# A recommendation tower on one core: layer 3 as a column for all tiles but the last, and K loaded in 21 transfers that follow the gathers

### What is the reference?

```python
e = jnp.stack([tbl_0[ids[:, 0]], ..., tbl_31[ids[:, 31]]], axis=1)      # 1024 x 32 x 64
z = jnp.sum(x, axis=-1)
outer = jnp.einsum('bpd,pde,bpe->bp', xi, kernels, xj)                  # 1024 x 496
h = jnp.concatenate([z, outer, dense_ctx], axis=1)                      # 1024 x 544
h = jnp.maximum(h @ W_top1 + b_top1, 0.0)                               # 544 -> 512
h = jnp.maximum(h @ W_top2 + b_top2, 0.0)                               # 512 -> 256
y = h @ W_top3                                                          # 256 -> 1
```

### What was edited?

K comes in 11 transfers of one unit and 10 of two units, where it came in transfers of 1, 2, 4, 4, 5, 8 and 7 units. Three transfers start at once; the others wait in groups: two transfers behind batch 0, three each behind batches 1, 2 and 3 (the last three of two units each), two behind each of batches 4, 5 and 6, and one behind batch 7. The load of w1 has no wait of its own any more and stands behind the last K transfer in the queue. Layer 3 of tiles 0 to 6 has the 128 samples as the stationary operand and the single column of `w3` as the moving one, so its result is a column on 128 partitions; ScalarE copies a 128x1 column, and the store writes it from 128 partitions. Tile 7 keeps the row.

```diff
-K_CHUNKS = [1, 2, 4, 4, 5, 8, 7]
-K_CHUNK_AFTER = {2: 0, 3: 1, 5: 3}
+K_CHUNKS = [1] * 11 + [2] * 10
+K_CHUNK_AFTER = {3: 0, 5: 1, 8: 2, 11: 3, 14: 4, 16: 5, 18: 6, 20: 7}
...
-        y_out = sb("y_out", [1, SAMPLES], f32)
+        y_out = sb("y_out", [1, ROWS], f32)
+        y_col = sb("y_col", [128, LAST], f32)
...
                 sp.dma_start(k_sb[:, cols], K[:, cols]).then_inc(k_in[c], 16)
                 u += n
-            gathers_in(sp, 0, 5)
             sp.dma_start(w1[:, :, :], W1.rearrange("p (k n) -> p k n", k=BLOCKS)).then_inc(w1_in, 16)
...
-                sp.dma_start(out_v[t:t + 1, :], y_out[:, t * ROWS:(t + 1) * ROWS]).then_inc(out_done, 16)
+                if t < LAST:
+                    sp.dma_start(out[t * ROWS:(t + 1) * ROWS, :], y_col[:, t:t + 1]).then_inc(out_done, 16)
+                else:
+                    sp.dma_start(out_v[t:t + 1, :], y_out[:, :]).then_inc(out_done, 16)
...
+            def layer3_column():
+
+                for j in range(H2 // 128):
+                    last = nc.tensor.matmul(bank[:, 2 * ROWS:2 * ROWS + 1], h2_t[:, j, :], w3[:, j:j + 1],
+                                            start=j == 0, stop=j == H2 // 128 - 1)
+                return last
...
                     if t:
-                        layer3()
+                        layer3_column()
...
-                    last = layer3()
+                    last = layer3() if t == LAST else layer3_column()
...
-                return nc.scalar.activation(y_out[:, t * ROWS:(t + 1) * ROWS], bank[0:1, 2 * ROWS:3 * ROWS], ACT.Copy)
+                if t < LAST:
+                    return nc.scalar.activation(y_col[:, t:t + 1], bank[:, 2 * ROWS:2 * ROWS + 1], ACT.Copy)
+                return nc.scalar.activation(y_out[:, :], bank[0:1, 2 * ROWS:3 * ROWS], ACT.Copy)
```

### Where does the old version spend its time?

The page is one execution under the profiler, slowest core; times in us unless marked ns, Lnnn a source line. Parts: engine busy times, 40 slices in busy tenths (PEclk is TensorE's granted clock), DMA queues, the critical chain, the costliest instruction groups (busy, mean ns, idle before and its releaser), DMA issues.

```text
span 410.4 us, 13221 instructions
## 1 busy us (share of the span) xinstructions
PE 377.9 (92%) x4685; PEld 282.0 (69%) x4685; DVE 342.3 (83%) x363; ACT 349.5 (85%) x2715; POOL 267.9 (65%) x287
## 2 busy tenths in 40 slices
PE   0267998999998999999999999999999999999997
PEld 0135666678866787568868787767778787777766
DVE  0149998988999888997889999799989999888982
ACT  0129996998899988999889998889899998899982
POOL 5777777777777777777776677778787875023000
PEclk9999999999999999999999999999999999999999
DMA  3777411111111111111111011111111110000000
GB/s 103 275 290 289 151 29 30 28 28 27 29 30 28 28 27 30 29 28 29 28 31 28 12 25 24 26 27 22 28 21 30 23 25 18 2 4 0 2 2 2
DMA packets 12051, 19.41 MB, mean 47 GB/s; under 512 B 6729, under 2 KB 6737, under 8 KB 11218
## 3 DMA queue, kind: packets, MB, share of 16 engines
q0 software_dynamic: 8192, 8.40, 10.4%
q1 hardware_dynamic: 3794, 10.17, 7.0%
HBM read 18.55 MB, written 0.00 MB: 45 GB/s over the span
## 4 chain that ended last, share of the span: by engine, by line
PE 77%; ACT 10%; POOL 4%; DVE 4%; issue 3%; DMA 2%; DVEq 0%
PE y L542 27%; PE y L530 21%; PE acc L562 11%; ACT prod L785 9%; PE bank L580 8%; POOL x L471 4%; PE bank L587 3%; DVE prod L741 2%; PE acc L573 2%; PE y L511 2%; DMA x<-in_tbl_dram,ids_sb 1%; DVE prod_t L720 1%; PE bank L594 1%; PE y L580 1%; ACT xt L798 1%
## 5 line engine op out<-in xcount | busy, mean ns | idle before, releaser
L785 ACT ACTIVATE prod<-prod 128x64 f32<-128x64 f32 x1316 | 314.2, 242 | 4.7 <-DVE prod L741 4.7
L471 POOL DMA_INDIRECT x<-in_tbl_dram,ids_sb x256 | 242.5, 947 | 77.1 <-issue 74.0
L785 ACT ACTIVATION_READ_ACCUMULATOR prod<-prod 128x1 f32 x1316 | 248.0, 188 | 0.0
L741 DVE TENSOR_TENSOR prod<-y,x 128x1024 f32<-128x1024 f32 x112 | 133.9, 1216 | 40.7 <-PE y L542 40.2
L542 PE MATMUL y<-k_sb,xt 64*128 64x512 f32 (+3 forms) x1088 | 149.0, 405 | 3.9 <-ACT xt L798 2.1
L720 DVE TENSOR_TENSOR prod_t<-y,xt 128x1024 f32<-128x1024 f32 x112 | 134.7, 1216 | 13.7 <-PE y L530 13.3
L530 PEld LDWEIGHTS y<-xt,k_sb 64*128 64x128 f32 x1792 | 109.3, 188 | 25.9 <-issue 9.9
L530 PE MATMUL y<-xt,k_sb 64*128 64x128 f32 x1792 | 118.6, 277 | 4.6 <-ACT xt L798 1.9
L542 PEld LDWEIGHTS y<-k_sb,xt 64*128 64x128 f32 x1088 | 80.7, 189 | 35.0 <-issue 15.7
L701 DVE TENSOR_REDUCE h_in<-prod 128x2 f32<-128x128 f32 (+14 forms) x108 | 61.6, 583 | 0.1
L454 POOL TENSOR_TENSOR prod<-prod 128x512 f32<-128x512 f32 (+10 forms) x25 | 24.6, 986 | 48.2 <-DVE prod L741 47.0
(11 more groups left out here) (40 smaller groups left out, 61.5 us busy)
## 6 DMA issues: line engine op xcount, KB each, us to landing
x<-in_tbl_dram,ids_sb POOLq DMA_INDIRECT x256, 2.4
k_sb<-in_L_rec_kernels_dram SPq DMA_DIRECT2D x2, 1024.0 KB, 4.8
k_sb<-in_L_rec_kernels_dram SPq DMA_DIRECT2D x1, 2048.0 KB, 7.7
k_sb<-in_L_rec_kernels_dram SPq DMA_DIRECT2D x1, 1792.0 KB
k_sb<-in_L_rec_kernels_dram SPq DMA_DIRECT2D x1, 1280.0 KB, 8.1
w<-in_W_top_dram SPq DMA_DIRECT2D x1, 1280.0 KB
k_sb<-in_L_rec_kernels_dram SPq DMA_DIRECT2D x1, 512.0 KB, 4.4
w<-in_W_top_dram SPq DMA_DIRECT2D x1, 512.0 KB
```

Of the source, the lines that this page charges most:

```text
L471: nc.gpsimd.indirect_dma_start(x[:, t % X_SLOTS, f * DIM:(f + 1) * DIM], None, tables[f], bass.IndirectOffsetOnAxis(ap=ids_sb[:, t, f:f + ...
L741: done = nc.vector.tensor_tensor(made.rearrange("b (n c) -> b n c", n=times), ys[:, :].rearrange("b (n c) -> b n c", n=times), other.to_br ...
L785: done = nc.scalar.activation(cols, cols, ACT.Copy, accum_out=h_in[:, t % 2, at:at + 1])
```

### What were the times without the change?

| | before |
|---|---|
| profiled execution: its own time / its span | 412.25 us / 410.4 us |
| busy over the span: PE, ACT, DVE, POOL | 92%, 85%, 83%, 65% |
| PE busy from 0 to 10, 10 to 20, 20 to 30, 30 to 40, 40 to 50 us | 0.16, 2.87, 5.60, 7.73, 9.86 us |
| DVE busy in the same stretches | 0.39, 1.22, 3.38, 10.00, 9.95 us |
| ACT busy in the same stretches | 0.00, 2.05, 1.95, 9.82, 10.00 us |
| DMA traffic in the same stretches | 105, 261, 286, 287, 196 GB/s |
| PE busy from 80 to 120 us | 39.63 us |
| PE's waits up to 70 us for gathered rows (L511) | 20.4 us in 4 waits |
| the seven K transfers (L422) are issued | between 1.25 and 25.48 us |
| SyncE's wait ahead of the load of w1 (L425) | 12.4 us |
| ACT's copy of a row of layer 3 (L811), 1x128 | 249 to 266 ns |
| granted TensorE clock | 1.00 in every stretch |

### What was expected?

The prediction took the waits through the gathers to bound tile 0 while K loads, and a nearly full TensorE after some 55 us. It summed 412.6 - 2.5 (K loads) - 0.5 (layer 3) = 409.6 us, range 408.6 to 411.6.

### Faster or slower?

Change in run time: -0.29%.

The changed kernel takes 411.28 us (median of 20 executions, 410.11 to 413.02) beside 412.53 us before (412.29 to 412.92): ratio 0.9971, 95% interval 0.9962 to 0.9980. It is 1.25 us faster; 3 us were forecast. Its times scatter over 2.9 us, where those of the kernel before scatter over 0.6 us. In the whole document medians are over all executions, and a ratio leaves out those that took over 1.5% more than the fastest one of the same kernel.

A forecast was written before the change was run, and what follows sets the result against it.

The forecast's parts named there:

- Batches 1 to 3, forecast: Tile 0: with 0.75 MB of K behind batch 1, batch 2 turns 3.2 us sooner, batch 3's copy moves 2.7 us.
- "Batch 4 keeps up": Tile 0: 1.6 MB of K behind batch 3 ends near 30.7 us, batch 4's copy wanted near 31; perhaps 0.2 us lost.
- The rival named beside the forecast: Tile 0: any K traffic slows gathers, batch 4 at 33.3 us; layer 3 costs 0.1 us more per tile; 413.3 us; slower 0.07.
- Layer 3, forecast 0.5 us: Six middle tiles: the column saves 0.1 us each, ScalarE's copy a few hundredths shorter; 0.5 us in all.
- The forecast of 2.5 us for the loads of K: Tile 0: 2.7 us from batch 3's earlier copy, less 0.2 us at batch 4; later K comes well ahead of use.

The follow-up runs named there:

- the two changed kernels: Kernel before with only K's loads changed, layer 3 a row: the 21 transfers, 411.45 us; those with less K behind batches 3 and 4, 410.45 us.

### Why was the prediction wrong?

Two words first. A batch is four gathers of tile 0, which TensorE waits for together and then turns. The lead of a kernel is how much sooner VectorE starts a product than it did in the kernel before; what is said of leads and of landings is read from one profiled execution of each kernel.

**The main cause.** The changed kernel gains 1.25 us and not 3.0, because the gathers of batches 4 and 5 in tile 0 still land late when batch 3 releases 1.5 MB of K and batch 4 releases 1 MB. With 0.5 MB behind each of the two and the rest behind batches 5, 6 and 7, all else as in the changed kernel, the median was 409.68 us, 2.83 us less than before. That gives back 1.6 of the 1.75 us that were missing; every execution of the changed kernel took longer (410.11 us and up) than four of this kernel's five (409.50 to 409.94); the fifth, 416.56 us, stood still for 5.6 us near its end, as told in the last section.

**Batches 1 to 3, forecast: batch 2 turned at 20.2 us, batch 3 copied at 25.7.** Right: 19.83 and 25.43 us, where it was 23.44 and 28.43. With small amounts of K behind batches 0 to 2 the gathers of batch 2 landed 2.5 us behind the start of the last one. VectorE's lead at this point was even larger, 3.6 us.

**"Batch 4 keeps up", at a cost of 0.2 us.** Too small. The K behind batch 3 was forecast to be through at 30.7 us, and it was: the DMA traffic of the changed kernel falls from 393 GB/s to 164 at 30.5 us. But the batch was not in with it; it was in at 31.76 us, and at 31.6 to 32.2 us in the four profiled executions that had the same amounts behind the batches. Where TensorE was fast by then, it stood idle 2.2 to 2.4 us for it; with full clock and the same amounts in 11 transfers the lead fell by 1.0 us there. The rival named beside the forecast, that any K traffic slows the gathers whatever its amount and batch 4 stays at 33.3 us, fell too: with 0.5 MB behind batch 3 the batch was turned at 29.87 us.

**After batch 4 only the supply of K was looked at, and not the gathers of batch 5.** This is the step that failed. The forecast took it that 2.5 us of lead would last once batch 4 was past. In the kernel before, batch 5 was in at 37.9 us: SyncE's load of w1, which waits for it, is issued then. TensorE turned it at 38.74, so it had 0.8 us to spare:

```profile
37.93 0.33 SPq L425 DMA_DIRECT2D w<-in_W_top_dram  x1
```

```profile
38.74 0.34 PE L511 MATMUL y<-ident,x 64*128 64x64 f32 x4
```

A lead of 2.5 us needs the batch at 36.2 us or sooner. But the changed kernel has the DMA engines nearly full from 33.5 to 36.3 us with the K behind batch 4, and batch 5 is turned at 38.15 us. What was left of the lead behind that point was 0.60 us in the changed kernel and 0.89 with 11 transfers and full clock. With 0.5 MB behind batch 4 it was turned at 35.70 us and the lead of 3.14 us went through.

How large this limit is in other executions is not shown. A lead of 0.9 us and the 0.5 us of layer 3 make 1.4 us, but ten of the changed kernel's twenty executions took 410.1 to 410.9 us, a gain of 1.6 to 2.4 us. So the likeliest reading is that batch 5 was in sooner in most of those than in the traces; no trace of one was kept.
**TensorE's clock was taken as full.** It was not, in two ways, and both are new costs. First, work that starts 3 us sooner can meet a TensorE that is still slow: the eight matmuls of unit 3, the first that need batch 3, took 2.08 us in the changed kernel, and 1.13 us in a run where they met the fast clock; before, when they ran at 28.9 us, they took 1.14. (The granted clock reads 1.00 in this stretch of either trace; the half speed is read from the doubled times.) Over units 3 and 4 the lead fell by 1.8 us in the changed kernel's trace and by 2.2 us in that of the kernel with less K behind batches 3 and 4 and layer 3 as a row; it fell by 0.3 to 0.5 us in the four traces with fast matmuls there. Secondly, the long waits for batches 4 and 5 are followed in some executions by half clock. In the changed kernel it lasted from about 39.7 to 43.1 us and took the last 0.7 us of lead (0.60 to -0.10). With the 11 transfers TensorE waited 2.25 and 1.96 us for the same batches, and the clock stayed full. Over the 20 executions, the ten whose mean granted clock is given as 1.0 have a median of 410.52 us, and the ten below it 412.00 us. So a lower clock goes with some 1.5 us and with much of the scatter; that is a correlation, not a test. Even the ten with full clock stay 0.8 us behind the 409.68 us with less K behind batches 3 and 4, so the late batches cost time without it too. Matmuls put into the idle time ahead of batch 5 did not help (411.81 us); in that trace the clock fell at the wait for batch 4, which they did not fill. The Trainium skill, in "TensorE: Matmul & The Clock Gate", section "Part 1: The HAM clock gate", states that the number of slow matmuls at a kernel's start varies from run to run of the same kernel. The traces here fit that, the matmuls of unit 3 taking 2.08 us in two and 1.13 or 1.14 us in four, but each is of another kernel, and none was traced twice.

**Layer 3, forecast 0.5 us.** Right in all, though the forecast's own terms, 0.1 us in each of six tiles, come to 0.6. TensorE's next matmul starts 0.47 us behind it in place of 0.53, ScalarE's copy takes 152 ns in place of 250, and the lead grows by about 0.08 us a tile. The kernel with the column alone has a median of 411.98 us beside 412.51.

**What a further gain would meet.** Even with 0.5 MB of K behind batches 3 and 4 the lead shrinks from 2.95 to 1.99 us in tile 1, where TensorE waits 0.8 us for a gathered row that GpSimd, at one gather in 1.25 us, does not start sooner. What tile 1 lets pass differs from trace to trace: a lead of 1.36 us went through whole, and of 0.49 us with the 11 transfers 0.03 was left. The forecast of 2.5 us for the loads of K is near what the smaller amounts bring (2.83 less the column's 0.5 is 2.3 us; with the row and these amounts it was 2.0 us), but it was forecast for amounts that do not bring it.

**What stays open.** Why the gathers of batch 5 land only at 38.1 us in the changed kernel, when the K of batch 4 has been through since 36.3 us, was not settled. Nor is it new: in the kernel before too the DMA traffic falls at about 36.3 us and batch 5 is in at 37.9. The DMA packets by queue from 34.5 to 36 us, changed kernel first, then the kernel before (q1 carries K, q0 the gathers):

```profile
q1 hardware_dynamic: 173, 0.63, 102.1%
q0 software_dynamic: 6, 0.01, 1.8%
```

```profile
q1 hardware_dynamic: 39, 0.56, 93.4%
q0 software_dynamic: 38, 0.05, 8.3%
```

K moves at the same rate, but in the changed kernel hardly any packet of a gather passes in this stretch. The Trainium skill, "DMA: Bandwidth & Descriptors", section "Queues, rings and completion order", states that a DMA engine takes turns, packet by packet, between the queues that it has work for. The counts of the kernel before (39 packets and 38) fit that; those of the changed kernel (173 and 6) fit it only if the gathers had few packets ready, which no view shows. With 11 transfers the counts are 75 and 60, and batch 5 is as late; so these counts are not the cause by themselves.

### What carries over to other kernels?

When a change lets a chain start sooner, go along it and ask of every later arrival how much earlier than its use it came before; unless the change moves that arrival too, the smallest of these margins (0.8 us at batch 5 here) limits the gain. An arrival that nobody waits for shows in the rows of another engine that waits for the same semaphore. When bulk loads share the DMA engines with small ones that are on the path, release only what will be used soon behind each of them. And when an engine's own speed varies, compare the scatter of the times, not only the medians, and do not take one trace for all executions.

### What did the runs show of the hardware that was not expected?

By the times of its matmuls TensorE was at half speed until a moment between 24 and 30 us in these traces, and the moment did not follow the work: among the six kernels that come to batch 3 near 25 us, with the same matmuls ahead of it, those that start near 26 us were slow in two traces (2.08 us) and fast in four (1.13 or 1.14 us). The granted clock reads 1.00 throughout this time, so it has to be read beside the times of single matmuls.

A store of 128 elements of 4 bytes from 128 partitions costs the DMA engines more than a row of the same 512 bytes. From 318 to 345 us, where four stores are issued, the hardware queue moves 720 packets in place of 152 for the same 0.01 MB, and the gathers' packets keep the engines busy for 31.4% of the time in place of 11.5%. The other traces agree: 29.6 to 32.0% with the column, 10.9 to 11.3% with the row. TensorE does not wait for it in the changed kernel's profile. But in the profiled execution of the kernel with the column and only 0.5 MB of K behind batches 3 and 4, VectorE stood still for 5.6 us in this very stretch, for nothing that the profile shows, and TensorE and ScalarE stood still for part of it:

```profile
329.72 1.23 DVE L730 TENSOR_TENSOR prod_t<-y,xt 128x1024 f32<-128x1024 f32 x1 [5.62 <-issue]
```

Among the kernels with column stores, 7 of 57 executions took 416 to 421 us, four of them among the 12 of the kernel with the column alone. With row stores no execution did, neither of the 11 of the two changed kernels nor of the 59 of the kernel before, one of which took 450.8 us. The stores are suspect; that they cause it was not tested, and the changed kernel itself had no such execution in 20.
